# An eleventh table selected by matmul, gathers in passes of three, features of all samples kept, and layer 2 by samples

## The diff under test

Table 3, of 1,250 rows, goes from the gathered to the matmul tables: eleven of these in 94 parts and 14 steps. Fifteen tables stay gathered. Three of them are gathered for 128 samples at a time, the other twelve in groups of four for 32 samples, so that a tile has five passes of three gathers, 60 in all, in a ring of nine buffers for their rows. `features_t` holds all 512 samples; the results of the tables are copied straight into it, and `whole_t` with its later copies is gone. The rings of tables and of ids have five buffers where they had three and four. The clearing of `pairs` moves from the start into the last step of the tables, and the clearing of `features_t` is split. Layer 2 takes the hidden features as the weights and `W_top2` as the moving operand, so that its result has samples on the partitions. VectorE adds the bias and then takes the maximum, multiplies by `W_top3` and sums in one instruction, which replaces layer 3 on TensorE. One matmul with the identity at the end turns the four columns of results to rows, and one store replaces three.

```diff
-HOT = (0, 2, 1, 7, 13, 16, 19, 21, 23, 25)
-HOT_PARTS = (10, 10, 8, 8, 8, 8, 8, 8, 8, 8)
-
-STEPS = ((0, 8, 2), (0, 0, 8), (1, 8, 2), (1, 0, 8)) + tuple((n, 0, 8) for n in range(2, len(HOT)))
+HOT = (0, 2, 3, 1, 7, 13, 16, 19, 21, 23, 25)
+HOT_PARTS = (10, 10, 10, 8, 8, 8, 8, 8, 8, 8, 8)
+
+STEPS = ((0, 8, 2), (0, 0, 8), (1, 8, 2), (1, 0, 8), (2, 8, 2), (2, 0, 8)) + tuple((n, 0, 8) for n in range(3, len(HOT)))
 STEP_PARTS = 8
 GATHERED = tuple(i for i in range(TABLES) if i not in HOT)
 
 UNIT, BLOCK = 32, 64
 TOGETHER = 4
 GROUPS = len(GATHERED) // TOGETHER
+SINGLE = len(GATHERED) % TOGETHER
 UNITS_PER_TILE = 4
-GATHERS = UNITS_PER_TILE * GROUPS
-
-RING = 4
-
-TURN_EARLY = {5 + u: u for u in range(7)}
+PASSES = 1 + UNITS_PER_TILE
+GATHERS = PASSES * GROUPS
+
+TURN_EARLY = {5 + p: p for p in range(9)}
...
-    table_ring, ids_ring = 3, 4
+    table_ring, ids_ring, rows_ring = 5, 5, 9
+    passes = tiles * PASSES
...
+        def samples_of(p):
+
+            t, h = p // PASSES, p % PASSES - 1
+            return (t * P, P) if h < 0 else (t * P + h * UNIT, UNIT)
+
+        def pass_columns(p):
+            first, size = samples_of(p)
+            slots_of = slice(first_gathered, first_gathered + SINGLE) if size == P else slice(first_gathered + SINGLE, FEATURES)
+            return features_t[:, first:first + size, slots_of]
+
+        def turned_pass(p):
+
+            first, size = samples_of(p)
+            return turn_ps[:, p % 2, 0:P * GROUPS].rearrange("p (b s) -> p b s", b=size)
+
+        last_turned = turn_ps[:, passes % 2, 0:UNIT * TOGETHER].rearrange("p (b s) -> p b s", s=TOGETHER)
...
+                    if n == 2:
+
+                        sp.wait_ge(hot_in[0], 16)
                     if of != STEPS[n - 1][0] or n == 0:
...
-                    if n == 1:
+                    if n == 3:
                         sp.dma_start(ids_sb[:, 2:, :], ids[:, 2:, :]).then_inc(ids_in, 16)
-                    if n == 2:
-                        sp.dma_start(whole_t[:, 0, :], dense_t).then_inc(dense_in, 16)
+                sp.dma_start(dense_sb[:, :], dense_t).then_inc(dense_in, 16)
...
                     pool.wait_ge(rows_found, 1 + min(t, 1))
-                    for h in range(UNITS_PER_TILE):
+                    for h in range(PASSES):
+                        p = PASSES * t + h
+                        if rows_ring <= p < rows_ring + EARLY:
+
+                            pool.wait_ge(step_used, [n for n, early in TURN_EARLY.items() if early == p - rows_ring][0] + 1)
+                        elif p >= rows_ring + EARLY:
+                            pool.wait_ge(turned, p - rows_ring - EARLY + 1)
...
-                    for first, end in ((0, BLOCK), (BLOCK, RING * BLOCK)) if of == n_hot - 1 else ((0, RING * BLOCK),):
-                        act.copy(features_t[:, first:end, 1 + of], hot_bank(of)[:, first:end]).then_inc(first_placed, 1)
-                    nc.scalar.activation(whole_t[:, 1 + of, RING * BLOCK:], hot_bank(of)[:, RING * BLOCK:], ACT.Copy).then_inc(whole_made, 1)
+                    for first, end in ((0, BLOCK), (BLOCK, batch)) if of == n_hot - 1 else ((0, batch),):
+                        act.copy(features_t[:, first:end, 1 + of], hot_bank(of)[:, first:end]).then_inc(hot_placed, 1)
...
-                nc.vector.memset(features_t[:, :, FEATURES:SLOTS], 0.0).then_inc(start_zeroed, 1)
+                nc.vector.memset(features_t[:, 0:batch // 2, FEATURES:SLOTS], 0.0).then_inc(start_zeroed, 1)
                 dve.wait_ge(first_ids_in, 16)
                 nc.vector.tensor_tensor(row_at[:, 0, :], ids_sb[:, 1, :], ids_sb[:, 0, :], ALU.add).then_inc(rows_found, 1)
-                nc.vector.memset(pairs[:, :, :, :, :], 0.0).then_inc(start_zeroed, 1)
-                dve.wait_ge(ids_in, 16)
-                starts = ids_sb[:, 0:1, :].broadcast_to([P, tiles - 1, GATHERS])
-                nc.vector.tensor_tensor(row_at[:, 1:, :], ids_sb[:, 2:, :], starts, ALU.add).then_inc(rows_found, 1)
+                nc.vector.memset(features_t[:, batch // 2:, FEATURES:SLOTS], 0.0).then_inc(start_zeroed, 1)
...
-                def place_whole(n):
-
-                    dve.wait_ge(gram_done, n - RING + 1)
-                    at = ring_at(n)
-                    nc.vector.tensor_copy(slots[:, 0:first_gathered, at:at + BLOCK],
-                                          whole_t[:, :, n * BLOCK:(n + 1) * BLOCK]).then_inc(whole_placed, 1)
...
+                    if n == 1 and c == 2:
+                        low_pieces(1, first_piece)
                     if n == 1 and c == 4:
-                        low_pieces(1, first_piece)
                         low_pieces(1, second_piece)
+                    if n == 3 and c == 0:
+                        find_other_rows()
+                    if n == n_steps - 1 and c in (1, 4):
+
+                        nc.vector.memset(pairs[:, c // 4, :, :, :], 0.0).then_inc(start_zeroed, 1)
...
+                def score(t):
+
+                    dve.wait_ge(layer2_done, t + 1)
+                    nc.vector.tensor_tensor(biased2[:, t % 2, :], layer2_at[t % 2], last_rows_sb[:, 0, :], ALU.add).then_inc(layer2_biased, 1)
+                    dve.wait_ge(layer2_biased, t + 1)
+                    nc.vector.scalar_tensor_tensor(weighed2[:, t % 2, :], biased2[:, t % 2, :], 0.0, last_rows_sb[:, 1, :], ALU.max, ALU.mult,
+                                                   accum_out=y_columns[:, t:t + 1]).then_inc(y_out, 1)
...
-                def layer2(t, at, parts=range(n2)):
-                    pe.wait_ge(layer1_out, (t + 1) * n1)
+                def layer2(t):
+
                     if t >= 1:
 
-                        pe.wait_ge(y_out, t)
-                    for m in parts:
-                        for i in range(n1):
-                            last = nc.tensor.matmul(at[m], w2_sb[:, i, m * P:(m + 1) * P],
-                                                    hidden1_t[:, i, :], start=(i == 0), stop=(i == n1 - 1))
-                    if m == n2 - 1:
-                        last.then_inc(layer2_done, 1)
-
-                def layer3(t, at, of_act, of_dve):
-                    pe.wait_ge(layer2_out, of_act)
-                    if of_dve > 0:
-                        pe.wait_ge(layer2_out_dve, of_dve)
-                    for i in range(n2):
-                        last = nc.tensor.matmul(at, w3_sb[:, i:i + 1], hidden2_t[:, t % 2, i, :], start=(i == 0), stop=(i == n2 - 1))
-                    last.then_inc(layer3_done, 1)
+                        pe.wait_ge(layer2_biased, t)
+                    for i in range(n1):
+                        if t == tiles - 1:
+                            pe.wait_ge(layer1_out, t * n1 + i + 1)
+                        elif i == 0:
+                            pe.wait_ge(layer1_out, (t + 1) * n1)
+                        last = nc.tensor.matmul(layer2_at[t % 2], hidden1_t[:, i, :], w2_sb[:, i, :],
+                                                start=(i == 0), stop=(i == n1 - 1))
+                    last.then_inc(layer2_done, 1)
...
-                turn_unit(7)
+                turn_pass(pass_of(7))
                 products(0)
                 products(1)
-                turn_unit(8)
+                turn_pass(PASSES * 2)
+                turn_pass(pass_of(8))
                 products(2)
-                turn_unit(9)
+                turn_pass(pass_of(9))
                 pe.wait_ge(w_summed, PAIR_PARTS)
                 layer1(0, (0, 1, 2, 3))
                 products(3)
-                turn_unit(10)
-                layer2(0, layer2_at)
+                turn_pass(pass_of(10))
+                layer2(0)
...
+                layer2(tiles - 1)
+                pe.wait_ge(y_out, tiles)
+                nc.tensor.matmul(y_rows_at, y_columns[:, :], ident[:, :], start=True, stop=True).then_inc(y_turned, 1)
```

More of the change, by code:

```diff
@@ L95, in dlrm_program @@
     act_share = [i for i, (n, c) in enumerate(hot_list) if c == 5]
-    assert GROUPS == 4 and len(GATHERED) % TOGETHER == 0 and hidden1 == 512 and 1 + n_hot + len(GATHERED) == FEATURES
+    assert GROUPS == SINGLE == 3 and hidden1 == 512 and 1 + n_hot + len(GATHERED) == FEATURES
     with ExitStack() as ctx:
@@ L109, in dlrm_program @@
         row_at = sbuf("row_at", [P, tiles, GATHERS], I32)
-        rows = sbuf("rows", [P, units, GROUPS, dim])
-        whole_t = sbuf("whole_t", [P, 1 + n_hot, batch])
-        features_t = sbuf("features_t", [P, RING * BLOCK, SLOTS])
+        rows = sbuf("rows", [P, rows_ring, GROUPS, dim])
+        dense_sb = sbuf("dense_sb", [P, batch])
+        features_t = sbuf("features_t", [P, batch, SLOTS])
         pairs = sbuf("pairs", [P, 2, 2, PAIR_PARTS, P])
@@ L119, in dlrm_program @@
         w2_sb = sbuf("w2_sb", [P, n1, hidden2])
-        columns_sb = sbuf("columns_sb", [P, n1 + n2 + n2])
-        b1_sb, b2_sb, w3_sb = columns_sb[:, 0:n1], columns_sb[:, n1:n1 + n2], columns_sb[:, n1 + n2:n1 + 2 * n2]
+        b1_sb = sbuf("b1_sb", [P, n1])
```

(134 more changed lines are left out.)

83 lines of the change are left out of this document (32 added, 51 removed).

## The program it belongs to

```python
# 512 samples, 26 tables of 128-wide rows: eighteen of 1,000 or 1,250 rows, seven of 12,500, one of 125,000
e = jnp.stack([tbl_f[ids[:, f]] for f in range(26)], axis=1)      # 512 x 26 x 128
combined = jnp.concatenate([dense[:, None, :], e], axis=1)          # 27 features
inter = jnp.einsum('bfd,bgd->bfg', combined, combined)[:, iu, ju]   # 351 pairs
h = jnp.concatenate([dense, inter, dense], axis=1)                  # 607
h = jnp.maximum(h @ W_top1 + b_top1, 0.0)                           # 512
h = jnp.maximum(h @ W_top2 + b_top2, 0.0)                           # 256
y = h @ W_top3                                                      # 512 x 1
```

## Baseline

| | |
|---|---|
| median of 3 runs | 109.49 us (108.23 to 110.85) |
| profiled execution | 107.63 us, span 105.8 us |
| PE busy | 93.7 us (89%) |
| DVE busy | 80.8 us (76%) |
| ACT busy | 83.8 us (79%) |
| POOL busy | 67.8 us (64%) |
| granted TensorE clock | 1.00 |

### Its profile

The page is one execution under the profiler, slowest core; times in us unless marked ns, Lnnn a source line. Parts: engine busy times, 40 slices in busy tenths (PEclk is TensorE's granted clock), DMA queues, the critical chain, the costliest instruction groups (busy, mean ns, idle before and its releaser), DMA issues. The chain is left out here.

```text
span 105.8 us, 2617 instructions
## 1 busy us (share of the span) xinstructions
PE 93.7 (89%) x960; PEld 77.4 (73%) x960; DVE 80.8 (76%) x195; ACT 83.8 (79%) x192; POOL 67.8 (64%) x72
## 2 busy tenths in 40 slices
PE   4954986999999999999999668999999949998993
PEld 2412853767788888888789558999899847987991
DVE  4669966999999999999954999669954686876010
ACT  0777399999989999997977999669956988487322
POOL 3477777787777887777877777777777787000000
DMA  2896999667749859999322221223222221100000
GB/s 72 268 322 163 279 275 373 249 166 269 273 140 321 268 159 348 413 382 255 92 50 56 50 56 50 56 60 90 56 51 60 70 53 50 31 0 0 0 0 0
DMA packets 7419, 15.68 MB, mean 148 GB/s; under 512 B 2156, under 2 KB 3439, under 8 KB 7151
## 3 DMA queue, kind: packets, MB, share of 16 engines
q1 hardware_dynamic: 4782, 10.66, 30.4%
q0 software_dynamic: 2048, 4.20, 14.1%
q10 hardware_dynamic: 576, 0.66, 2.2%
HBM read 15.51 MB, written 0.00 MB: 147 GB/s over the span
## 5 line engine op out<-in xcount | busy, mean ns | idle before, releaser
L311 POOL DMA_INDIRECT rows<-in_gathered_tables,row_at x64 | 66.9, 1045 | 21.4 <-issue 19.2
L700 PE MATMUL gram_ps<-one_hot,table_hi 128*128 128x512 f32 x84 | 34.1, 406 | 4.3 <-DVE one_hot L530 1.6
L702 PE MATMUL gram_ps<-one_hot,table_lo 128*128 128x512 f32 x84 | 32.9, 392 | 0.0
L553 DVE COPY pairs<-gram_ps 27x128 f32<-27x128 f32 (+3 forms) x76 | 25.4, 334 | 9.3 <-PE gram_ps L639 8.3
L530 DVE TENSOR_SCALAR one_hot<-hot_ids_sb,row_ids 128x512 fp32r<-128x512 int32 x74 | 31.5, 483 | 0.0
L439 ACT COPY pairs<-gram_ps 27x128 f32<-27x128 f32 (+3 forms) x68 | 22.7, 334 | 3.4 <-PE gram_ps L639 2.6
L700 PEld LDWEIGHTS gram_ps<-one_hot,table_hi 128*128 128x128 f32 x84 | 15.8, 188 | 10.4 <-issue 3.0
L702 PEld LDWEIGHTS gram_ps<-one_hot,table_lo 128*128 128x128 f32 x84 | 15.8, 188 | 2.7
L639 PE MATMUL gram_ps<-features_t 128*59 128x56 f32 x512 | 15.6, 219 | 1.1 <-DVE pairs L553 0.9
L639 PEld LDWEIGHTS gram_ps<-features_t 128*59 128x59 f32 x512 | 14.7, 134 | 2.3 <-issue 1.8
L647 PE MATMUL layer_ps<-pairs,w_pairs_sb 128*128 128x128 f32 x104 | 13.3, 281 | 1.7 <-DVE pairs L565 1.7
(11 more groups left out here) (47 smaller groups left out, 71.5 us busy)
## 6 DMA issues: line engine op xcount, KB each, us to landing
table_sb<-in_hot_tables SPq DMA_DIRECT2D x9, 512.0 KB, 5.3
hot_ids_sb<-in_hot_ids SPq DMA_DIRECT2D x10, 256.0 KB, 4.9
rows<-in_gathered_tables,row_at POOLq DMA_INDIRECT x64, 4.6
w_pairs_sb<-in_w_pairs SPq DMA_DIRECT2D x1, 1024.0 KB, 9.3
w_again_sb<-in_w_again SPq DMA_DIRECT2D x1, 1024.0 KB, 12.1
table_sb<-in_hot_tables ACTq DMA_DIRECT2D x1, 512.0 KB, 4.7
w_sb<-in_w SPq DMA_DIRECT2D x1, 512.0 KB, 13.4
whole_t<-in_dense_t SPq DMA_DIRECT2D x1, 256.0 KB, 5.0
```

The costliest lines, as they stand in the source:

```text
L311: pool.indirect_dma_start(rows[:, UNITS_PER_TILE * t + h, m, :], None, gathered_tables, bass.IndirectOffsetOnAxis(ap=row_at[:, t, at:at + ...
L553: last = nc.vector.tensor_copy(*pair_block(n, j, k))
L700: nc.tensor.matmul(hot_bank(of), table_hi[:, n % 3, own], one_hot_at(i), start=(begins and c == 0), stop=False)
L702: last = nc.tensor.matmul(hot_bank(of), table_lo[:, n % 3, own], one_hot_at(i), start=False, stop=(ends and c == count - 1))
```

## A guess before measuring

The prediction took TensorE as the bound, with the gathers close behind. Plus 5.0 and 0.5, minus 2.0, minus 3.0 made plus 0.5 us, so 109.6 us, with a range of 107.0 to 112.0 us.

## On the chip

The edit cost 4.9% of the run time.

The changed kernel takes 113.45 us as the median of ten runs (113.0 to 115.27), against 109.46 us (107.38 to 110.85) before. The ratio is 1.0489, with a 95% interval of 1.0433 to 1.0545: slower by about 5.3 us. (The medians lie only 4.0 us apart because some executions of the kernel before ran at a granted clock of 0.95 to 0.97 and took up to 110.9 us, and the ratios leave these out.) The profiled execution has a span of 111.6 us at a granted clock of 1.00; before it was 105.8 us.

A forecast was written before the change was run, and what follows sets the result against it.

The forecast's parts named there:

- What was meant to pay for the table: Table stage and second stage: earlier loads with later clearing, minus 2.0 us, and a shorter second stage, minus 3.0 us.
- The table costs 5.0 us, and VectorE adds half a microsecond: Table stage: ten more parts on TensorE add 5.0 us; VectorE's added one-hots and low parts hold it back 0.5 us.
- The 3.96 us counted for a full step of eight parts: Table stage on TensorE: a full step takes 3.96 us, 0.50 us a part, the basis for the table's 5.0 us.
- Loading tables early and clearing `pairs` later takes off 2.0 us: Start of the table stage: five table buffers and clearing moved from the start save 2 us of late-table wait and stops.
- The wait of 1.50 us: Table stage: TensorE lost 1.50 us to one late table in a ring of three, and about as much in following stops.
- The second stage gets 3.0 us shorter: Second stage: layer-3 groups and four transposes gone give 3.7 us, some 0.7 us of it turning into waits for product copies.
- layer 3 for 1.6 us on the path: Second stage on TensorE: four layer-3 groups of at most 0.60 us leave, three of them count, about 1.6 us.
- The wait for rows: Second stage: with 60 gathers instead of 64 finishing some 5 us earlier, TensorE's wait of 1.46 us for rows goes.
- The strongest way to the other side: Full VectorE and ScalarE block the start's gain, products' copies keep the second stage long: 3 us more, 113 us; chance 0.2.

## Afterwards

### Why the prediction was wrong

The prediction was 109.6 us, no change that counts; measured were 113.45 us, a ratio of 1.0489, about 5.3 us more. The main cause is the eleventh table selected by matmul. With its ten parts left out and all the rest of the change kept, the changed kernel took 108.28 us, 5.2 us less. The four gathers that it replaces had held TensorE up only once, for 1.46 us. What was meant to pay for the table was counted at 5.0 us and came to nothing together.

- **The table costs 5.0 us, and VectorE adds half a microsecond: right in size.** Measured were 5.2 us by the times and 5.6 us by the last turn of rows before the products (59.80 us, and 54.23 us without the table). The 3.96 us counted for a full step of eight parts are one without a turn of rows. With the turns, seven full steps took 29.05 us in the kernel before, 29.40 us in the changed one and 29.44 us without the table, so the extra table did not lengthen them. What lengthened them is not VectorE alone either: with ScalarE's copies halved they took 28.11 us.
- **Loading tables early and clearing `pairs` later takes off 2.0 us: this is the step that failed most.** With the loads and the clearing of before put back, the changed kernel took 112.13 us, so the two together cost 1.3 us. With only the clearing put back at the start it took 111.61 us, so the late clearing costs 1.8 us and the early loads give about 0.5 us (112.13 minus 111.61; the two runs were on different chips, but in their traces the tables end 0.5 us apart too).
  - The step rested on a misreading. The wait of 1.50 us was taken for one for a late table. But the table had landed by 5.87 us, its high pieces were made by 6.93 us, and TensorE went on at 10.66 us, when VectorE had made the low piece (9.88 to 10.56 us) behind five one-hots. The change makes that piece earlier, behind three of them, and with that TensorE went on at 9.37 us. It did so at 9.79 us with the loads and the clearing of before. No run put that order back alone.
  - The first two tables did end 2.25 us earlier (18.82 against 21.07 us), but with the loads and the clearing of before they still ended at 19.24 us. The third table then stopped TensorE for 1.52 us, as the second had done for 1.03 us: TensorE waited for VectorE's one-hots, and VectorE for ScalarE's bank, a copy of the high piece. That ScalarE had just copied out a table is not the reason, as with that copy halved the step took as long (5.91 against 5.89 us). Even without the extra table, the first of the full-step tables started only 0.7 us earlier than before (20.39 against 21.07 us), and by the last turn before the products nothing of it was left (54.23 us in both).
  - The clearing costs only 0.36 us at the start, where VectorE otherwise waits 1.64 us for ids. In the last table step it delayed VectorE's sums of the weights; ScalarE waited 2.12 us for them in its fixed order, with the copy that the products need queued behind, and TensorE stood still for 1.40 us. With that copy put first, the stop was gone and the kernel took 112.76 us.
- **The second stage gets 3.0 us shorter: it got 1.0 to 1.3 us shorter** (from the first products to the start of the last matmul group 48.61 us before and 47.56 us after; to the end of ScalarE's last copy 49.51 and 48.24 us). I took layer 3 for 1.6 us on the path. Layer 2 by samples without layer 3, put alone into the kernel before, gave a ratio of 0.9986 (0.9921 to 1.0052), so at most 0.9 us: TensorE's freed time became waits for VectorE's copies (0.92 us) and for rows (1.57 us). The wait for rows did go in the changed kernel, and the stretch from the seventh to the ninth group of products fell from 9.96 to 8.23 us. Elsewhere it was given back. TensorE waited 0.60 and 0.70 us for ScalarE's copies of turned rows, of which a tile has five now. The stretch from the first products to layer 1 grew from 9.04 to 9.37 us; that was the late clearing again, as with the clearing at the start it is 9.01 us. At the end VectorE waited 1.59 us for ScalarE's copies and then had no gap through a scoring and its last copies, and layer 1 of the last tile waited 0.79 instead of 0.43 us. The scoring alone does not do this: with only layer 2 changed, that wait was 0.33 us.
- **ScalarE's copies of 512 samples were not in the sum.** A copy to scattered columns takes 0.89 us of ScalarE's time from start to start, where the two halves had taken 0.40 and 0.33 us. With copies of 256 samples seven full steps took 28.11 instead of 29.40 us. How much of the 0.35 us by which these steps are longer than before comes from the copies is not shown.

In the traces the parts close. The last turn before the products starts 5.57 us later, and all of this goes with the eleventh table. The gap between it and the products is 1.32 us longer (1.88 against 0.56 us). The second stage gives back 1.05 us. That makes 5.84 us, as much as the start of the last matmul group moved (103.40 to 109.24 us); the times of all runs say about 5.3 us. The exact share of the order of ScalarE's work, beside the clearing that made it matter, is left open: the two runs that removed the stop gained 0.7 and 1.8 us.

The strongest way to the other side was named, 113 us, with the reason that the start's gain would not arrive and the second stage would stay long. It was given 0.2, and its number came out. Its reasons held in part: the start's gain was lost before the products, but the second stage did get shorter, and the stop that the late clearing made was not among them.

### What to carry to other kernels

Trading a transfer for arithmetic pays only where the transfer ends the wait. Here the gathers held TensorE up for 1.46 us once, and the table that replaced four of them cost 5.2 us on a TensorE that had hardly a gap there. Before counting an engine's removed work as a gain, follow the chain through it: where VectorE's copies or a transfer come next, the time turns into a wait. Clearing a buffer belongs where its engine waits anyway, and not into the last step before a handover whose order is fixed. And where a profile puts a wait down to an instruction that had ended long before, as the 1.50 us here to high pieces done 3.7 us earlier, look for what else the engine needs before taking the wait off.

### What was not expected of the hardware

A clearing of 2,560 elements a partition on GpSimd took 2.27 us, and one of VectorE's one-hots that ran beside it took 2.73 us where the median is 0.48 us. The Trainium skill, "SBUF — State Buffer", section "SBUF: two separate sides", says that a VectorE instruction in one of its two-port modes and a GpSimd instruction take turns on one pair of ports, under an exclusive lock held for a whole instruction. The trace agrees if the one-hot ran in such a mode, which no run here shows: the one-hot ended at 14.68 us, after the clearing (11.74 to 14.01 us).

ScalarE's copy of 512 elements from PSUM to columns 128 bytes apart took 1.13 us as the median, against 0.65 us for 256 such elements and 0.45 us for 256 adjacent ones in the kernel before.
